# Relative attention: next head's tables made in chunks inside this head's batches, stacks refilled batch by batch, products written in halves

## What was changed

The tables get a second buffer and a PSUM bank of their own (`pt`, taken from the second bank of `po`); VectorE alone copies them. The chunks for the next head stand between the score and turn steps of this head's batches 1 to 6, three, three, three, three, two and two of them. The border is gone: batches follow one another across heads with the same lag of two, and all groups have one form. `q` and the far keys have one buffer and are reloaded batch by batch; the ring `ss` has 3 places in the place of 4. The write of the products is cut into two by pairs of query blocks and again into two by partitions, each of the latter with 320 of the 384 columns. In the rotary attention VectorE copies only the first 512 columns of the turned blocks and ScalarE the other 768. The arrays `aff` and `slot` are allocated later.

```diff
-                for tiles, sem, count in (((0,), weighed, 2 * n - 1), ((1, 3), weighed_a, n), ((2,), weighed, 2 * n)):
-                    pe.wait_ge(sem, BASE + count)
+                for tiles, sem in (((0,), weighed), ((1, 3, 2), weighed_a)):
+                    pe.wait_ge(sem, BASE + n)
...
                 def keep(u, n):
 
                     v.wait_ge(summed, BASE + n - UT + 1)
-                    for x, part in ((0, slice(0, S)), (2, slice(2 * S, CAUSAL))):
-                        v.wait_ge(turned, BASE + 3 * n + x + 1)
-                        v.tensor_copy(w[:, u, part], tr[:, part]).then_inc(weighed, 1)
+                    v.wait_ge(turned, BASE + 2 * n + 1)
+                    v.tensor_copy(w[:, u, 0:S], tr[:, 0:S]).then_inc(weighed, 1)
...
                 def keep(u, n):
-                    a.wait_ge(turned, BASE + 3 * n + 2)
+                    a.wait_ge(turned, BASE + 2 * n + 2)
                     a.wait_ge(summed, BASE + n - UT + 1)
-                    a.copy(w[:, u, S:2 * S], tr[:, S:2 * S]).then_inc(weighed_a, 1)
+                    a.copy(w[:, u, S:CAUSAL], tr[:, S:CAUSAL]).then_inc(weighed_a, 1)
 
...
-    X, N, LAG, RB, AHEAD_G = 8, B * H, 2, 3, 4
+    X, N, LAG, RB, RS, AHEAD_G = 8, B * H, 2, 3, 3, 4
     CH = P // X
     PITCH = S + P
     WIN = 2 * P
...
+    CHUNKS = ((), (0, 1, 2), (3, 4, 5), (6, 7, 8), (9, 10, 11), (12, 13), (14, 15), ())
     with Phase(net, tag) as ph:
-        q = ph.sb("q", [P, 2, B, S], BF16)
...
         kh = ph.sb("kh", [P, B, FAR], BF16)
         tb = ph.sb("tb", [P, 2, TW], BF16)
...
-                def spread(n):
-                    sp.wait_ge(staged, BASE + 2 * n + 2)
-                    out = slab(n)[0:NT * GBLOCK].rearrange("(i x) -> i x", i=NT)[:, 0:GROW].rearrange("i (q e) -> q i e", e=EXT)
-                    sp.dma_start(out, gs[:, :, :]).then_inc(wrote, 16)
+                def load_far(h, b):
+                    sp.dma_start(q[0:rows, b, :], net.QS[n, :, :]).then_inc(loaded[b], 16)
+                    sp.dma_start(kl[0:rows, b, :], net.KLS[n, :, :]).then_inc(loaded[b], 16)
+                    sp.dma_start(kh[0:rows, b, :], net.KHS[n, :, :]).then_inc(loaded[b], 16)
+
+                def load_key(h, b):
...
+                def refill(n):
+                    h, b = divmod(n, B)
+                    if h + 1 < H:
+                        sp.wait_ge(scored, BASE + NT * n + NT)
+                        load_far(h + 1, b)
+                    if h + 2 < H:
+                        load_key(h + 2, b)
+                        if b == B - 1:
+                            load_table(h + 2)
+                    if b == B - 3 and h + 1 < H:
+                        sp.wait_ge(valued, BASE + B * h + B)
+                        load_values(h + 1)
+
+                def spread(n, y):
+                    sp.wait_ge(staged, BASE + 2 * n + y + 1)
+                    out = slab(n)[0:NT * GBLOCK].rearrange("(i x) -> i x", i=NT)[2 * y:2 * y + 2, 0:GROW].rearrange("i (q e) -> q i e", e=EXT)
+                    half = P // 2
+                    sp.dma_start(out[0:half, :, half:EXT], gs[0:half, 2 * y:2 * y + 2, half:EXT]).then_inc(wrote[y], 16)
+                    sp.dma_start(out[half:P, :, 0:HALF_W], gs[half:P, 2 * y:2 * y + 2, 0:HALF_W]).then_inc(wrote[y], 16)
 
                 def fetch(n):
-                    sp.wait_ge(wrote, BASE + 16 * n + 16)
...
                 def chunk(h, c):
                     kv = k[:, h % 2, :, :].rearrange("r b (i s) -> r s b i", i=NT)
-                    bank = sc[c % 2]
                     if c == 0:
-                        pe.wait_ge(keyed, BASE + 48 * h + 48)
-                    if c < 2:
-                        pe.wait_ge(full, BASE + NT * B * h)
-                    else:
-                        pe.wait_ge((dtab_a, dtab_v)[c % 2], BASE + CH // 2 * h + c // 2)
+                        pe.wait_ge(keyed[h % 2], BASE + 16 * (B + 1) * (h // 2 + 1))
+                    pe.wait_ge(dtab, BASE + CH * h + c)
                     for s in range(X):
                         x = X * c + s
                         at = keysL + 191 - x
...
-                def border(h):
-
-                    for c in range(CH):
-                        if h < H:
-                            chunk(h, c)
-                        if h and c in FIRST:
-                            turn(h - 1, B - 2, FIRST.index(c))
-                        if h and c in SECOND:
-                            turn(h - 1, B - 1, SECOND.index(c))
-                        if h and c in SUMS:
-                            group(h - 1, 1, SUMS.index(c))
-                        if not h and 4 <= c < 4 + 2 * AHEAD_G:
-                            positions((c - 4) // 2, c % 2)
-
-                for h in range(H):
-                    border(h)
...
+                def group(x):
+                    g, last = x % (B // U), U * x + U - 1
+                    pe.wait_ge(valued, BASE + last + 1)
+                    pe.wait_ge(copied, BASE + x)
+                    for J in range(NT):
+                        pe.wait_ge(weighed[J % 2], BASE + 2 * last + J // 2 + 1)
+                        for u in range(U):
+                            m = pe.matmul(po[VW * u:VW * (u + 1), :], v1[:, U * g + u, J, :], w[:, u, J, :],
+                                          start=J == 0, stop=J == NT - 1, skip_group_check=True)
+                        m.then_inc(summed, 1)
+
+                for c in range(CH):
+                    chunk(0, c)
+                    if c >= CH - 2 * AHEAD_G:
+                        positions((c - CH + 2 * AHEAD_G) // 2, c % 2)
+                for n in range(N + LAG):
+                    h, b = divmod(n, B)
+                    new = CHUNKS[b] if h + 1 < H else ()
+                    if n < N:
+                        scores(n, 0)
+                        scores(n, 1)
+                    for c in new[0:1]:
+                        chunk(h + 1, c)
+                    if n >= LAG:
+                        turn(n - LAG, 0)
+                        turn(n - LAG, 1)
+                    if n < N:
+                        scores(n, 2)
+                        scores(n, 3)
+                    if n + AHEAD_G < N:
+                        positions(n + AHEAD_G, 0)
+                    for c in new[1:2]:
+                        chunk(h + 1, c)
+                    if n >= LAG:
+                        turn(n - LAG, 2)
+                    if n + AHEAD_G < N:
+                        positions(n + AHEAD_G, 1)
+                    if n >= LAG:
+                        turn(n - LAG, 3)
+                    for c in new[2:3]:
+                        chunk(h + 1, c)
+                    if n >= LAG and (n - LAG) % U == U - 1:
+                        group((n - LAG) // U)
 
             @block.vector
             def _(v):
...
+                def find(n, I):
+                    x = n % RS
                     if I == 0:
                         v.wait_ge(biased_, BASE + n + 1)
-                        v.wait_ge(blocks, BASE + NT * (n - R + 1))
+                        v.wait_ge(blocks, BASE + NT * (n - RS + 1))
                     v.wait_ge(scored, BASE + NT * n + I + 1)
...
+                for n in range(N + LAG):
+                    h, b = divmod(n, B)
+                    new = CHUNKS[b] if h + 1 < H else ()
+                    if n < N:
+                        find(n, 0)
+                        find(n, 1)
+                    for c in new[0:1]:
+                        table(h + 1, c)
+                    if n >= LAG:
+                        keep(n - LAG, 0)
+                    if n < N:
+                        find(n, 2)
+                        find(n, 3)
+                        negate(n)
+                    for c in new[1:2]:
+                        table(h + 1, c)
+                    if n >= LAG:
+                        keep(n - LAG, 2)
+                    for c in new[2:3]:
+                        table(h + 1, c)
 
             @block.scalar
```

More of the change, by code:

```diff
@@ L2043, in heads_relative @@
         tr = [ph.ps(f"tr{i}", [P, S]) for i in range(2)]
[L2044 to L2048, removed]
+        po = ph.ps("po", [P, S])
+        pt = ph.ps("pt", [P, S])
+        (tabled, dtab, ground, staged, biased_, scored, full, negated, powered,
+         blocks, summed, copied, valued, made, placed, stored) = (ph.sem(x) for x in
+            ("tabled", "dtab", "ground", "staged", "biased", "scored", "full", "negated",
+             "powered", "blocks", "summed", "copied", "valued", "made", "placed", "stored"))
+        wrote = [ph.sem(f"wrote{y}") for y in range(2)]
+        keyed = [ph.sem(f"keyed{x}") for x in range(2)]
+        vloaded = ph.sem("vloaded")
+        loaded = [ph.sem(f"loaded{b}") for b in range(B)]
         fetched = [ph.sem(f"fetched{i}") for i in range(RB)]
         weighed = [ph.sem(f"weighed{i}") for i in range(2)]
-        stored = [ph.sem(f"stored{i}") for i in range(2)]
         keysL, posF, posL = EXT, 2 * EXT, 2 * EXT + P
```

(150 more changed lines are left out.)

146 lines of the change are left out of this document (57 added, 89 removed).

## The computation

```python
# L0_attn_b: b = 8, t = 512, 16 heads of 8
Q, K, V = heads(x @ Wq.T), heads(x @ Wk.T), heads(x @ Wv.T)
rel = arange(t)[None, :] - arange(t)[:, None]
rel_pos = clip(rel + 64, 0, 127)
p2c_pos = clip(-rel + 64, 0, 127)
scores = einsum('bhqd,bhkd->bhqk', Q, K) * scale
c2p = take_along_axis(einsum('bhqd,shd->bhqs', Q, pos_key) * scale, rel_pos)
p2c = take_along_axis(einsum('bhkd,shd->bhks', K, pos_query) * scale, p2c_pos)
probs = softmax(scores + c2p + swapaxes(p2c, -1, -2))
ctx = einsum('bhqk,bhkd->bhqd', probs, V)
```

## The kernel as it stood

| What | Measured |
|---|---|
| median of 3 runs | 4018.68 us (4016.15 to 4024.18) |
| the profiled execution, and its span | 4023.54 us, 4021.6 us |
| busy in the span: TensorE, VectorE, ScalarE, GpSimd | 2941.2, 2056.7, 1579.9, 1079.1 us |
| relative attention: first chunk, last addition of scores | 655.9 us, 2046.9 us |
| rotary attention: first and last turn of blocks | 3102.9 us, 3517.3 us |
| copies of rotary `tr` to `w` on VectorE, shortest / longest (x256) | 411 ns, 694 ns |
| copy of 128x768 from PSUM on ScalarE (L2300) | 798 ns |

### Profiler output for the unedited kernel

How to read it: one execution, slowest core, us unless ns; L and a number is a source line. 1 busy time by engine, 2 the same in 40 slices (tenths; PEclk the granted TensorE clock), 3 DMA queues, 4 the chain that set the end, 5 groups by cost and what they waited for, 6 DMA issues and landing times. The chain is left out here.

```text
span 4021.6 us, 75081 instructions
## 1 busy us (share of the span) xinstructions
PE 2941.2 (73%) x25448; PEld 2094.0 (52%) x25448; DVE 2056.7 (51%) x5783; ACT 1579.9 (39%) x2822; POOL 1079.1 (27%) x1867
## 2 busy tenths in 40 slices
PE   6887934777787777777759675688855888836888
PEld 2444222555555555555543464688823444436887
DVE  3454753444444444444447665444344888844443
ACT  4554022555554555554531242111112777701111
POOL 1332033222222222222320242444333000014443
PEclk9998965777777778877778786899977999958899
DMA  1000045555544555554430100000012111110000
GB/s 35 1 1 1 5 159 168 144 143 148 148 128 122 144 144 152 144 147 122 129 98 9 69 2 1 1 1 2 13 63 74 36 36 36 31 49 1 1 2 22
DMA packets 248576, 274.65 MB, mean 68 GB/s; under 512 B 36068, under 2 KB 233318, under 8 KB 247912
## 3 DMA queue, kind: packets, MB, share of 16 engines
q1 hardware_dynamic: 248296, 270.80, 24.2%
HBM read 126.01 MB, written 144.70 MB: 67 GB/s over the span
## 5 line engine op out<-in xcount | busy, mean ns | idle before, releaser
L2252 DVE CUSTOM_DVE_ANT_0 rh_ss<-rh_sc,rh_bf 128x512 f32<-128x512 f32 x512 | 334.5, 688 | 445.7 <-PE rh_sc L2169 400.5
L2177 PE MATMUL rh_tr<-idf,rh_ss 128*128 128x128 f32 x2048 | 382.5, 330 | 4.1 <-ACT rh_w L2306 2.5
L2365 POOL TENSOR_TENSOR rh_bf<-rh_bf,rh_d 128x384 f32<-128x384 f32 x128 | 127.9, 999 | 903.6 <-DMA rh_bf<-GD 360.2
L2151 PE MATMUL rh_psG<-rh_tb,rh_q 128*128 128x384 bf16 x512 | 148.2, 377 | 286.0 <-ACT rh_gs L2300 285.6
L2300 ACT COPY rh_gs<-rh_psG 128x768 f32<-128x768 f32 x256 | 204.3, 798 | 368.2 <-DMA GD<-rh_gs 198.3
L2312 ACT ACTIVATE rh_ss<-rh_ss,rh_nm 128x512 f32<-128x512 f32 x512 | 327.8, 718 | 0.0
L2177 PEld LDWEIGHTS rh_tr<-idf,rh_ss 128*128 128x128 f32 x2048 | 303.4, 173 | 31.8 <-issue 4.7
L2134 PEld LDWEIGHTS rh_sc<-rh_k,rh_tb 128*128 128x128 bf16 x2048 | 213.2, 122 | 123.3 <-issue 67.0
L2134 PE MATMUL rh_sc<-rh_k,rh_tb 128*128 128x32 bf16 x2048 | 233.5, 233 | 51.2 <-DMA rh_vs<-VD 37.9
L1985 ACT ACTIVATE yh_e<-yh_e,yh_nm 128x512 f32<-128x512 f32 (+3 forms) x512 | 245.9, 553 | 32.9 <-DVE yh_nm L1954 32.9
L1951 DVE CUSTOM_DVE_ANT_0 yh_e<-yh_sc,yh_mask 128x512 f32<-128x512 f32 (+3 forms) x512 | 219.8, 485 | 60.3 <-PE yh_sc L1903 60.3
(11 more groups left out here) (466 smaller groups left out, 7068.9 us busy)
## 6 DMA issues: line engine op xcount, KB each, us to landing
GD<-rh_gs SPq DMA_DIRECT2D x128, 768.0 KB, 4.5
rh_bf<-GD SPq DMA_DIRECT2D x128, 384.0 KB, 4.9
rh_bf<-GD SPq DMA_DIRECT2D x128, 128.0 KB, 4.7
rh_k<-KS SPq DMA_DIRECT2D x16, 384.0 KB, 5.9
rh_q<-QS SPq DMA_DIRECT2D x16, 384.0 KB, 8.5
yh_q<-QS SPq DMA_DIRECT2D x128, 48.0 KB, 1.7
yh_k<-KS SPq DMA_DIRECT2D x128, 48.0 KB, 1.8
rh_kl<-KLS SPq DMA_DIRECT2D x16, 240.0 KB, 6.1
```

Of the source, the lines that this page charges most:

```text
L2151: m = pe.matmul(psG[:, i, 0:EXT], q[:, h % 2, b, I * P:(I + 1) * P], tb[:, h % 2, 0:EXT], start=True, stop=True)
L2177: m = pe.transpose(tr[J % 2][:, I * P:(I + 1) * P], ss[:, b % R, I, J * P:(J + 1) * P], net.idf[:, :])
L2252: v.tensor_tensor_reduce(ss[:, x, I, :], sc[I % 2][:, :], bf[:, n % RB, at:at + S], 1.0, -3e38, ALU.add, ALU.max, mx[:, x, I:I + 1]).then_ ...
```

## Timing with the edit

New time over old: 0.8885, so faster.

The kernel went from 4021.43 us (4016.15 to 4027.62) to 3572.99 us (3566.49 to 3580.25), medians of four runs each; the ratio is 0.8885, with a 95% interval from 0.8863 to 0.8907. The forecast was 3765 us, range 3700 to 3870: right in its direction, 192 us too slow, and with its range wholly above the result.

What follows compares the result with a forecast made beforehand. TensorE was to set the relative attention's pace: 1052 - 65 = 987 us, plus 165 for imperfect overlap, about 1150 of 1394. Saving 240 there and 15 in the rotary attention, 4019 became 3764, likeliest 3765 us, range 3700 to 3870.

Steps and rivals of the forecast that it cites:

- the work of that wait into the slack of the batches: Relative attention: table chunks, behind GpSimd's 543 us in 16 border waits, move into TensorE's slack in the remaining 850 us.
- TensorE keeps its 1052 us: Relative attention: TensorE's busy time stays 1052 us, less what groups at borders lose, and sets the pace.
- the 987 of the sum: Relative attention: TensorE's 1052 us less 65 us for groups at borders, before 165 us is added.
- The groups at borders lose 4 us a head: Head borders: four quarter groups take 7.7 us against 3.64 for a whole group; 4 us for 16 heads, 65 us.
- The batches are paced by the circle of staging and writing, 6.5 us each: Relative attention between borders: staging and writing pace 850 us, some 6.5 us a batch, and TensorE has slack.
- 17% for uneven chunks and handovers, 165 us: Relative attention: uneven chunks, score-bank handovers and the first head's unoverlapped tables add 165 us to 987, about 1150.
- The rotary attention, 15 us forecast: Rotary attention: VectorE gives up its smaller copy, ScalarE becomes the limit; of 50 us, 15 counted as saved.
- The way to the other side, a SyncE that cannot keep up, 4080 us: Relative attention: SyncE's ordered transfers make batches 11 us, 1408 us for 128, the whole 4080 us; slower given 0.05.

## Looking back

### Why the direction was right and the time 192 us too slow

**The main cause.** The change gains 448 us, and most of it because the tables of the next head are made inside the batches and not in a border of their own, 16 chunks of narrow matmuls between the batches of two heads. With the write of the products divided and the next head's loads in pieces on the kernel before, but its border left, the program took 3845.85 us; the changed one takes 3572.99. In the relative attention the step between these two is 266 us of 435. In the other direction, the changed kernel with its 16 chunks back in one lump took 3862.37 us. From the last batch of one head to the first of the next the interval fell from 34.8 us to 5.5, and GpSimd's wait for tables, 543 us in 16 waits, to 20 us. The prediction had this cause: it moved the work of that wait into the slack of the batches. What it had wrong is how much TensorE time the new order would take.

**"TensorE keeps its 1052 us": the step that failed.** The prediction took TensorE's busy time as the trace before had it, 1052 us, took off 65 us for the groups at borders, and added 165 us for imperfect overlap: 1152, called 1150, where the stage took 961. TensorE was busy for 861 of them, 126 us less than the 987 of the sum, and the other 100 us take the place of the 165. These two differences, 126 and 65 us, make up the miss of 189 us but for the rounding. The larger one is the clock. Busy times of TensorE are times at the clock it was granted: in the kernel before a transpose took 275 ns on average at full clock and 425 at half. The granted clock was 0.76 of full over the batches and borders before, a mixture of the levels 1.2 and 2.4 GHz, and 0.96 after. For the same work, without the first tables, TensorE was busy 1031 us before and 841 after. Since it was busy for 91% of the changed stage, it set the pace there, and 1031 us of work could not have fitted into the 924 us that it took. That the clock came back with the border gone is shown by the changed kernel with its chunks in one lump, where nothing but their place differs: over the batches TensorE was busy 921 us at 0.82, against 841 at 0.96.

The clock had been low in most of the places where TensorE had waited: over the inner heads it was 0.65 behind batches 0 and 1 and 0.70 in the interval behind batch 2, in which TensorE was idle for more than half of the time; behind batches 5 and 6, with TensorE busy for 85%, it was 1.00. In the changed kernel it was 1.00 in seven of the eight intervals of a head and 0.78 in the one behind batch 0, where TensorE still waits. But the border had 0.68 with TensorE busy for 86% of it, so waiting alone does not account for the clock, and what does stays open. The Trainium skill, in "TensorE: Matmul & The Clock Gate", section "HAM oscillation — how this bites in real kernels", says that waits for DMA between short stretches of matmuls let the engine be throttled again and again, and that an order without those waits brings the clock back. By that rule the trace agrees for the batches, and the mean of a transpose fell from 331 to 283 ns; the border, busy and slow, it does not explain. Filled waits were not enough either: with 1536 unused transposes placed in TensorE's waits, borders and loads as before, the clock rose to 0.80 only, and the kernel took 4071.8 us.

**"The groups at borders lose 4 us a head": a clock read as a form.** A group is the sum of four batches with the values. The prediction compared a quarter of a group at 1.93 us in a border with a whole one at 3.64 us among the batches, and blamed the splitting. The quarter that it had read lay in a stretch granted 0.50, the whole one in a stretch at 1.00. The windows of the kernel before around both:

```profile
911.25:914.85 3.60, 3.60 (x34) 0.97 (x34) 0.00 (x0) 3.40 (x6) 0.00 (x0) 1.00 0.64 214
...
942.55:944.40 1.85, 1.85 (x10) 0.20 (x8) 0.69 (x2) 0.00 (x0) 0.00 (x0) 0.50 0.00 0
```

In the next border of the same trace the four quarters were granted 0.50, 0.78, 1.00 and 1.00, and at full clock one takes 1.06 us, in the timeline:

```profile
1030.06 1.93 PE L2187 MATMUL rh_po<-rh_w,rh_v 128*32 128x512 f32 x8
1032.83 1.32 PE L2187 MATMUL rh_po<-rh_w,rh_v 128*32 128x512 f32 x8
1035.83 1.07 PE L2187 MATMUL rh_po<-rh_w,rh_v 128*32 128x512 f32 x8
1037.72 1.06 PE L2187 MATMUL rh_po<-rh_w,rh_v 128*32 128x512 f32 x8
```

Four quarters at 1.06 us are 4.2 us against 3.64: the form costs 0.6 us a head, 10 us in all and not 65. All groups together fell by 44 busy us, from 156.8 to 112.8, most of it the clock.

**"The batches are paced by the circle of staging and writing, 6.5 us each": half right.** ScalarE cannot stage the next products before the last are written, nor TensorE make more before they are staged. The mean hid unlike batches, from 4.6 to 13.7 us. The divided write alone took the kernel before to 3950.8 us, so the circle was real, and a shorter one is worth 75 us there. A second cost was not seen: the next head's stacks, 992 KB in four loads issued within 2 us ahead of the write for batch 5 of each head, made that write land after about 10 us, and in the stretch looked at no compute engine was busy for 3 us. With the same loads in pieces behind the writes, all issued by batch 6, the kernel took 3957.2 us, 79 us less; whether the pieces or their place count was not tried. Both together gain 190 us. In the batches this makes the room that the chunks then fill: from batch 0 to 7 a head takes 52.9 us before, 42.3 with both transfer changes, and 52.9 with the chunks added. In the changed kernel itself the division alone is worth less: with the write whole again it took 3598.1 us, 25 us more. TensorE, busy for 91%, mostly sets the pace there, but the circle is not gone: of the 83 us in which TensorE is idle, most are a wait for the staging. The waits, for the kernel before and for the changed one:

```profile
PE rh_psG L2151 <- ACT rh_gs L2300: 275.6, 124, 9.3
```

```profile
PE rh_psG L2163 <- ACT rh_gs L2294: 76.2, 38, 4.1
```

What the loads in pieces are worth in the changed kernel was not measured. The Trainium skill, in "DMA: Bandwidth & Descriptors", section "Rules for kernel authors", advises against cutting a transfer into partition halves, since they share the engines. No run here cut by partitions alone; the cut that was made also starts the first pair of query blocks earlier and writes 640 KB in place of 768, and as a whole it gained.

**"17% for uneven chunks and handovers, 165 us": too large by 65 us.** The stage took 100 us more than TensorE was busy, 17 of them while the first tables were made and 83 in the batches. This is the second term of the miss.

**The rotary attention, 15 us forecast.** It fell from 414.4 to 392.7 us, 22 us. VectorE gave up its smaller copy to ScalarE; it went from 88 busy us in 100 to 81 and ScalarE from 78 to 87, so ScalarE is now the busiest, as the prediction said.

**The way to the other side, a SyncE that cannot keep up, 4080 us.** It was closer than the result shows. SyncE's queue waited 932 us for staged products before and 99 us after, and some 24 us for other things, so nearly all of its slack is used: it makes 11 issues a batch in place of 5, most of 0.4 to 0.6 us. But the prediction's 11 us a batch did not come: the longest interval by its median, 10.1 us, is the one with a group and three chunks on TensorE, and no single interval took more than 10.8 us.

### What to carry to other kernels

Before you sum an engine's busy time into a forecast, take TensorE's at the clock that the new schedule will be granted: read the granted clock of the stretch, compare one operation at either level in the same trace, and give the sum for both. A mean per step hides the step that matters; list the steps of one period, and look for a burst of bulk loads just ahead of a small transfer on which the pipeline hangs. Spreading such loads costs nothing in bytes, but the last piece must be issued a full transfer time before its first use: with the keys up to a batch later, the last at batch 7 in place of 6, the whole gain was undone (4039.8 against 3957.2 us).

### What the runs showed that was not expected

The chunks of tables hardly depend on the clock: 16 narrow matmuls take 0.88 us at 0.50 (first line below, which holds one chunk of the kernel before) and some 0.8 us at 1.00 (between 999.88 and 1000.68 us in the changed kernel); the mean of one over all is 233 ns before and 232 after. So this work, heavy by count, gained next to nothing by the better clock, and lost nothing where the clock was low.

```profile
944.42:945.30 0.88, 0.88 (x20) 0.82 (x16) 0.00 (x0) 0.00 (x0) 0.00 (x0) 0.50 0.00 0
...
1010.15:1043.99 33.84, 28.90 (x344) 22.25 (x344) 11.68 (x30) 12.52 (x30) 5.34 (x11) 0.69 0.33 72
```

The second line is a whole border of the kernel before. TensorE is busy for 28.9 of 33.8 us by the profile and is still granted only 0.69 of its clock, while the batch interval of the changed kernel that follows is busy for 75% and granted all of it. The busy share of a stretch did not tell its clock here.

```profile
916.98:922.48 5.50, 4.12 (x36) 3.27 (x36) 4.11 (x11) 4.91 (x9) 1.10 (x4) 1.00 0.64 174
```

Two transfer changes gained more together than apart: 75 us and 79 us alone, 190 us together, each against the kernel before on its chip. Why they add up to more is not shown.
